# The last layer of a four-layer graph network moved from a loop of its own into the last four bodies of the main loop

### What does this kernel compute?

```python
h = jnp.maximum(_layernorm(x, axis=-1), 0.0)
x = x + _L3_gnn_ref(h, adj, L3_gnn_weight, L3_gnn_bias)

def _L3_gnn_ref(x, adj, weight, bias):
    y = jnp.einsum('nm,bmd->bnd', adj, x)
    out = jnp.einsum('bnd,do->bno', y, weight) + bias
    return out
```

### Which lines change?

The separate block of the last layer is gone (in the diff, `last` stands once for each engine: SyncE, VectorE, GpSimd, ScalarE, TensorE). Group c's sums are placed at side place `LAST_PLACES[c]`, counted from body 14 in nines; its statistics three places earlier, its rows two earlier, its product, the addition to x and the store two places later. It reuses tiles of the other layers, and two of the four banks of `side_ps` for the sums and two for the product. The rows' low part is now GpSimd's. The bias comes by TensorE: a row of ones (one partition) times the bias's high and low fp16 parts, two matmuls of 512 columns per half group, that start the accumulation of the product.

```diff
+LAST_BODY = GROUPS - 2
+LAST_PLACES = [2, 4, 6, 8, 10, 12, 14, 16, 18, 19, 20, 21, 22, 23, 25, 31]
...
-            step(dve.tensor_copy(k.conv_bias[:, 0, :], rows[:, ROWS["conv_bias"], :]))
+            split_of(k.conv_bias[:, HI, :], k.conv_bias[:, LO, :], rows[0:1, ROWS["conv_bias"], :])
+            step(dve.memset(k.ones[:], 1.0))
...
+class Last:
+
+    def __init__(self, body, place):
+        def at(p):
+            return [At(0, c) for c in range(GROUPS) if LAST_PLACES[c] == p]
+        p = (body - LAST_BODY) * 9 + place
+        self.stats, self.rows, self.sums, self.out = at(p + 3), at(p + 2), at(p), at(p - 2)
 
...
+        conv_full = y
+        conv_rows = [att_rows[:].rearrange("p a c b f -> p a (c b f)").rearrange("p a (b f) -> p a b f", b=GROUP), wh]
+        conv_aT = [att_hT, kT[0]]
+        sum_ps = side_ps[:, 2:4, :]
+        last_ps = side_ps[:, 0:2, :].rearrange("p c t -> p (c t)").rearrange("p (b f) -> p b f", b=GROUP)
...
+                tail = isinstance(g.index, int) and g.index >= LAST_BODY
+                self.last = [Last(g.index, place) if tail else None for place in range(8)]
+                self.last += [Last(g.index - 1, 8) if tail else None]
+                self.ending = Last(g.index, 8) if tail else None
...
+            def last(now, place):
+                if now.last[place]:
+                    for at in now.last[place].out:
+                        sp.wait_ge(conv_x_ready, (at.index + 1) * 2)
+                        sp.dma_start(dram["out"].rearrange("b n d -> n b d")[:, group(at.index), :],
+                                     k.x[:, group(at.index), :]).then_inc(stored, 16)
...
+            def last(now, place):
+                if not now.last[place]:
+                    return
+                for at in now.last[place].stats:
+                    dve.wait_ge(x_done, (at.index + 1) * CHUNKS)
+                    if at.index > 0:
+                        dve.wait_ge(conv.moments_ready, at.index * GROUP)
+                    for b in range(GROUP):
+                        stats(conv, at, b)
+                    moments(conv, at)
+                for at in now.last[place].out:
+                    for i in range(2):
+                        dve.wait_ge(conv_y_ready, at.index * 2 + i + 1)
+                        xh = k.x[:, bass.ds(at.index * GROUP + 2 * i, 2), :]
+                        dve.tensor_tensor(xh, xh, last_ps[:, 2 * i:2 * i + 2, :], ALU.add).then_inc(conv_x_ready, 1)
+                for at in now.last[place].sums:
+                    for c in range(CHUNKS):
+                        dve.wait_ge(conv_a_hi, at.index * CHUNKS + c + 1)
+                        dve.tensor_tensor(conv_aT[at.parity][:, LO, c, :], sum_ps[:, c, :], conv_aT[at.parity][:, HI, c, :],
+                                          ALU.subtract).then_inc(conv_a_lo, 1)
 
...
+            def last(now, place):
+                if not now.last[place]:
+                    return
+                for at in now.last[place].rows:
+                    pool.wait_ge(conv.rows_hi, at.index + 1)
+                    pool.tensor_tensor(conv_rows[at.parity][:, LO], conv_full[:], conv_rows[at.parity][:, HI],
+                                       ALU.subtract).then_inc(conv.rows_lo, 1)
+                for at in now.last[place].stats:
+                    rstd(conv, at)
...
+            def last(now, place):
+                if not now.last[place]:
+                    return
+                for at in now.last[place].sums:
+                    if at.index == 0:
+                        act.wait_ge(v_ready, GROUPS * 2)
+                        act.wait_ge(scores_ready, GRAPHS)
+                    if at.index > 1:
+                        act.wait_ge(conv_y_ready, (at.index - 1) * 2)
+                    for c in range(CHUNKS):
+                        act.wait_ge(conv_a_ready, at.index * CHUNKS + c + 1)
+                        act.copy(conv_aT[at.parity][:, HI, c, :], sum_ps[:, c, :]).then_inc(conv_a_hi, 1)
+                for at in now.last[place].rows:
+                    act.wait_ge(conv.rstd_step, (at.index + 1) * 4)
+                    if at.index == 0:
+                        act.wait_ge(gat_done, GROUPS)
+                        act.wait_ge(mixed_in, GROUPS * 2)
+                        act.wait_ge(att_hT_in, GROUPS * HT_DMAS)
+                    act.wait_ge(conv.rows_lo, at.index)
+                    for b in range(GROUP):
+                        act.activation(conv_full[:, b, :], k.x[:, at.index * GROUP + b, :], ACT.Relu,
+                                       scale=conv.rstd[:, b:b + 1], bias=conv.neg_mean[:, b:b + 1]).then_inc(conv.full_ready, 1)
+                    act.wait_ge(conv.full_ready, (at.index + 1) * GROUP)
+                    if at.index > 1:
+                        act.wait_ge(conv_a_ready, (at.index - 1) * CHUNKS)
+                    act.copy(conv_rows[at.parity][:, HI], conv_full[:]).then_inc(conv.rows_hi, 1)
...
             def mix_and_close(now, i):
+                if now.late and 0 < i < 4 and now.last[0]:
+                    pe.wait_ge(conv_x_ready, 2 * sum(len(now.last[p].out) for p in range(2 * i + 1)))
                 if now.now:
...
+            def last(now, work, place):
+                for at in work.out:
+                    pe.wait_ge(conv_x_ready, at.index * 2)
+                    if now.late:
+                        i = (place - 1) // 2
+                        pe.wait_ge(mixed_ready, now.mixing(min(i, 1)).n + 1)
+                        pe.wait_ge(x_ready, now.closing(i).n + 1)
+                    for i in range(2):
+                        for m in (HI, LO):
+                            pe.matmul(last_ps[:, 2 * i:2 * i + 2, :], k.ones[:], k.conv_bias[:, m:m + 1, :].broadcast_to([1, 2, FEATURES]),
+                                      start=m == HI, stop=False, skip_group_check=True)
+                    pe.wait_ge(conv_a_lo, (at.index + 1) * CHUNKS)
+                    for b in range(GROUP):
+                        last = product(pe, last_ps[:, b, :], lambda a, c: conv_aT[at.parity][:, a, c, nodes(b)],
+                                       lambda m, c: k.w[:, m, SPLIT["conv"] + c, :], start=False, loose=True)
+                        if b % 2:
+                            last.then_inc(conv_y_ready, 1)
+                for at in work.sums:
+                    pe.wait_ge(conv.rows_lo, at.index + 1)
+                    pe.wait_ge(conv_a_lo, at.index * CHUNKS)
+                    pe.wait_ge(masked, GRAPHS * 2)
+                    for c in range(CHUNKS):
+                        for b in range(GROUP):
+                            last = product(pe, sum_ps[:, c, nodes(b)], lambda a, i: conv_rows[at.parity][:, a, b, half(c)],
+                                           lambda m, i: k.adjT[:, m, :], chunks=1)
+                        last.then_inc(conv_a_ready, 1)
...
                         elif p % 2 == 1 or p == 8:
                             others(now, p // 2)
+                        work = now.last[p] if p < 8 else now.ending
+                        if work:
+                            last(now, work, p)
...
-def conv_layer(nc, sem, dram, k):
...
-            conv_bias = sb("conv_bias", [P, 1, FEATURES])
+            conv_bias = sb("conv_bias", [1, 2, FEATURES], F16)
+            ones = sb("ones", [1, P], F16)
...
-        for layer in (graph_layers, conv_layer):
-            layer(nc, sem, dram, k)
+        graph_layers(nc, sem, dram, k)
```

More of the change, by code:

```diff
@@ L316, in graph_layers @@
             settled = sem("mid_settled")
-        gat, att, gru = Norm("gat"), Norm("att"), Norm("gru")
+        gat, att, gru, conv = Norm("gat"), Norm("att"), Norm("gru"), Norm("conv")
         streams = [Stream(j) for j in range(2)]
@@ L386, in graph_layers @@
         x_done = sem("gru_x_done")
+        conv_full = y
[3 more added lines that the diff above has]
+        last_ps = side_ps[:, 0:2, :].rearrange("p c t -> p (c t)").rearrange("p (b f) -> p b f", b=GROUP)
+        conv_a_ready = sem("conv_a_ready")
+        conv_a_hi = sem("conv_a_hi")
+        conv_a_lo = sem("conv_a_lo")
+        conv_y_ready = sem("conv_y_ready")
+        conv_x_ready = sem("conv_x_ready")
+        stored = sem("conv_stored")
         gat_hT_in = sem("gat_hT_in")
@@ L608, in body @@
                     turn_state(now.before[1])
+                for place in range(-1, 3):
+                    last(now, place)
                 if now.load:
@@ L625, in body @@
                     turn_prob(now.scored(2))
+                for place in range(3, 8):
+                    last(now, place)
             pipeline(sp, body)
+            sp.wait_ge(stored, GROUPS * 16)
         @block.vector
@@ L857, in body @@
                     renew(before)
+                last(now, -1)
                 if now.scored(0):
@@ L864, in body @@
                     finish(now.ended)
+                last(now, 0)
                 others(now, 0)
+                last(now, 1)
                 if now.start:
```

(56 more changed lines are left out.)

### What did one profiled run look like?

The page is one execution under the profiler, slowest core; times in us unless marked ns, Lnnn a source line. Parts: engine busy times, 40 slices in busy tenths (PEclk is TensorE's granted clock), DMA queues, the critical chain, the costliest instruction groups (busy, mean ns, idle before and its releaser), DMA issues. The chain is left out here.

```text
span 1387.2 us, 29776 instructions
## 1 busy us (share of the span) xinstructions
PE 1165.3 (84%) x10214; PEld 687.3 (50%) x10214; DVE 934.6 (67%) x2743; ACT 936.6 (68%) x1931; POOL 874.6 (63%) x843
## 2 busy tenths in 40 slices
PE   0346678699999999989999999998999999985676
PEld 0233444455555555555555555555555555442565
DVE  6356765668686768677777686868576665442897
ACT  1356777686868686868786868686777774542664
POOL 3233554677676767776868676767576675432685
PEclk9977779899999999999999999999999999997799
DMA  4223455444445545454545564443343252100123
GB/s 142 57 65 77 101 97 104 88 92 85 92 85 93 85 83 92 86 78 84 96 83 97 83 99 80 86 82 66 73 85 70 54 104 53 32 16 16 46 91 106
DMA packets 372609, 111.14 MB, mean 80 GB/s; under 512 B 352112, under 2 KB 372336, under 8 KB 372464
## 3 DMA queue, kind: packets, MB, share of 16 engines
q1 hardware_dynamic: 372464, 109.29, 41.2%
HBM read 12.79 MB, written 8.39 MB: 15 GB/s over the span
## 5 line engine op out<-in xcount | busy, mean ns | idle before, releaser
L61 PE MATMUL mid_gate_ps<-mid_aT,w_split 128*128 128x512 f16 x1152 | 259.4, 379 | 6.7 <-ACT mid_r L1157 6.7
L61 PEld LDWEIGHTS mid_gate_ps<-mid_aT,w_split 128*128 128x128 f16 x1152 | 109.2, 98 | 142.9 <-ACT mid_r L1157 14.8
L980 POOL TENSOR_TENSOR mid_prob<-mid_score,mid_prob 128x512 f16<-128x512 f32 x128 | 167.5, 1328 | 12.2 <-ACT mid_prob L1197 12.2
L941 POOL TENSOR_TENSOR mid_rh<-mid_r,mid_rh 128x512 f16<-128x512 f32 x96 | 109.6, 1162 | 97.6 <-ACT mid_rh L1163 97.6
L1188 ACT ACTIVATE mid_score<-mid_score,mid_row_min 128x128 f32<-128x128 f32 x512 | 160.4, 392 | 7.5 <-DVE mid_row_min L756 7.5
L930 POOL TENSOR_TENSOR mid_new<-mid_new,mid_h 128x512 f32<-128x512 f32 x96 | 121.3, 1281 | 68.7 <-ACT mid_new L1142 68.5
L756 DVE CUSTOM_DVE_ANT_0 mid_score<-mid_side_ps,mask_bias 128x128 f32<-128x128 f32 x512 | 113.8, 284 | 34.8 <-issue 17.9
L61 PE MATMUL mid_a_ps<-mid_aT,w_split 128*128 128x512 f16 x576 | 132.4, 379 | 3.8 <-DVE x_res L745 3.8
L61 PE MATMUL mid_a_ps<-mid_rh,w_split 128*128 128x512 f16 x576 | 132.3, 379 | 1.0 <-POOL mid_rh L941 0.8
L61 PE MATMUL mid_gate_ps<-mid_hT,w_split 128*128 128x512 f16 x576 | 132.9, 380 | 0.1
L935 POOL TENSOR_TENSOR mid_hT<-mid_h,mid_hT 128x512 f16<-128x512 f32 x64 | 72.7, 1157 | 88.3 <-ACT mid_hT L1152 88.3
(11 more groups left out here) (163 smaller groups left out, 2657.5 us busy)
## 6 DMA issues: line engine op xcount, KB each, us to landing
x_res<-in_x SPq DMA_DIRECT2D x16, 512.0 KB, 4.7
out<-x_res SPq DMA_DIRECT2D x16, 512.0 KB, 2.9
raw_weights<-in_weights SPq DMA_DIRECT2D x1, 3328.0 KB, 16.5
mid_probT<-mid_prob SPq DMA_TRANSPOSE x64, 4.5
mid_mixedT<-mid_mixed_split SPq DMA_TRANSPOSE x64, 2.8
rows<-in_rows SPq DMA_DIRECT2D x1, 512.0 KB, 4.1
mid_rows<-mid_hT SPq DMA_TRANSPOSE x32, 4.7
raw_weights<-in_weights SPq DMA_DIRECT2D x1, 256.0 KB, 2.8
```

The lines of the kernel that those rows point to most:

```text
L61: last = pe.matmul(out, stationary(a, c), moving(b, c), start=start and c == 0 and n == 0, stop=stop and c == chunks - 1 and n == len(PART ...
L941: pool.tensor_tensor(rh[:, LO, c, :], r[:, c, :], rh[:, HI, c, :], ALU.subtract).then_inc(rh_lo, 1)
L980: pool.tensor_tensor(prob[x.parity][:, LO, heads(h), :], score[x.parity][:, heads(h), :], prob[x.parity][:, HI, heads(h), :], ALU.subtract ...
```

### How fast was the old version?

| | before |
|---|---|
| time, median of 3 runs | 1389.52 us (1388.35 to 1391.27) |
| profiled execution, time and span | 1389.01 us, span 1387.2 us |
| PE, DVE, ACT, POOL busy | 1165.3, 934.6, 936.6, 874.6 us |
| last layer's statistics, mean of one of 4 a group (L227, L231) | 411 ns, 158 ns |
| its normalisation, one of 4 a group (L1741) | 589 ns |
| its rows' high copy (L1754), low part (L1706), one a group | 1046 ns, 1504 ns |
| its sums' high copy (L1749), low part (L1703), 2 a group | 570 ns, 681 ns |
| its bias addition (L1728), one a group | 2366 ns |

### What did the forecast say?

TensorE was taken to bound the loop's last bodies, GpSimd's chain the separate last layer. Loop end 1278.4 us plus 62 net body growth, 3 waits and 25 tail gave 1368 us; the prediction was 1369 us, range 1356 to 1384.

### Did it help?

New time over old: 1.0134, so slower.

The changed kernel takes 1408.22 us (median of 4 runs, 1406.51 to 1411.19) against 1390.05 us beside it: a ratio of 1.0134, 95% interval 1.0113 to 1.0155 (the ratio is worked out from all single runs; the quotient of the two medians is 1.0131). It is slower by 18 us, where 20 us less was forecast.

What follows compares the result with a forecast made beforehand.

Steps and rivals of the forecast that it cites:

- The separate stretch goes, apart from the last group's tail of about 25 us: After the loop: the last layer's separate 108.8 us stretch disappears; only the last group's tail, about 25 us, stays unhidden.
- 15 groups bring 15 x 5.1 = 77 us of TensorE work: Last bodies: each group's sums (1.5 us), product (2.7 us) and bias matmuls (0.9 us) add 77 us of TensorE work.
- About 15 of 17.3 us of idle time take some of that work: TensorE from 1230 us on: idle time, mostly the transpose wait, absorbs about 15 us, so bodies grow by 62 us net.
- 3 us for waits where the new pieces stand in a step's chain: Last bodies: extra ScalarE, VectorE and GpSimd pieces in a recurrent step's chain add 3 us of waits.
- The sum: Whole kernel: loop end at 1278.4 us, plus 62 of body growth, 3 of waits and 25 of tail, gives 1368 us.
- The strongest way to slower, 1418 us: Last bodies: sums' copies and subtractions, 2.5 us a group, delay each step and no idle fills; slower had chance 0.09.

### Why was the prediction wrong?

**The main cause.** The change is slower because, in the bodies that took in the last layer, GpSimd's fixed order puts a piece of the last layer, the low part of its rows, ahead of the low part of the recurrent step's reset state, while ScalarE's order delivers that piece's input later than the step's. Three times (in the first and third slot of the first of the four bodies and the second slot of the next) TensorE waited 5.7 to 6.6 us, 18.6 us together, and ran the matmuls behind each wait at about half the clock, some 7 us more. With nothing changed but GpSimd's order in three places the kernel took 1388.11 us, ratio 0.9976 (0.9962 to 0.9990) to the kernel before, instead of 1408.22 us and 1.0134. By the ratios that is 22 us, more than the whole loss of 18 us. It explains the loss, and not the whole miss: the kernel with the order mended is still 19 us over the forecast of 1369 us. Its trace shows further new waits (below), which no run removed, so their cause is read from the timeline.

Step by step:

- *The separate stretch goes, apart from the last group's tail of about 25 us.* Right in kind; the tail was 20.3 us, 4.7 us less than put down. It was added up from the old ending, in which the product of the group before it (2.8 us and a wait of 0.9 us) ran between the last group's sums and its product; that is no longer there. The guess that TensorE's clock falls was right: after 11.0 us of idle time the granted clock was 0.50 and the 24 matmuls of the sums took 2.74 us instead of 1.50 us.
- *15 groups bring 15 x 5.1 = 77 us of TensorE work.* The pieces were right: a group's bias, product and sums began 1.0, 2.6 and 1.3 us apart at full clock. The rows show 84.4 us busy for them because some ran at a slower clock. All TensorE busy time in these bodies grew by 89.3 us, 12 us over the forecast's 77 us.
- *About 15 of 17.3 us of idle time take some of that work.* This came out nearly as said. The waits that the kernel before had there for the state's transpose, the end of the step and the addition to x made 17.7 us in all; 4.0 us of them were left, and the longest, 11.3 us, was gone: the matmuls of three groups' products and sums stand in its place.
- *3 us for waits where the new pieces stand in a step's chain.* This step failed. The new waits made some 32 us, and so TensorE's idle time from 1110 us on rose from 20.7 to 39.5 us instead of falling. The largest part is the cause above: 18.6 us of waits for the reset state, and 7 us more for the slow matmuls behind them. Three other kinds make 13 us. One wait of 5.2 us and one of 4.7 us stand on the last layer's own chain (sums, copy, subtraction, product, addition to x), in the third body, where the groups follow each other place by place: TensorE's sums for one group began at 1320.08 us, as VectorE ended the low part of the sums of the group before (1318.70 us plus 1.28 us), which came in its order behind the statistics and the addition of other groups. The waits for the reset gate on ScalarE rose from 1.2 to 4.4 us. The longest of these, 3.9 us, has the shape of the main cause: ScalarE normalised and copied the last layer's rows (1281.15 to 1284.3 us) ahead of the gate. It stayed at 3.9 us with GpSimd's order mended. That these orders on VectorE and ScalarE cause the waits was read from the timeline and not tried. With GpSimd's order mended the idle time was 23.5 us, still more than before.
- *The sum.* 1278.4 + 62 + 3 + 25 = 1368 us. The bodies ended at 1386.5 us instead of 1343.4 us, 43 us later: 34 us of idle time more than the forecast left (39.5 us against 20.7 - 15 = 5.7 us), and 12 us of busy time more, less the 3 us allowed for waits. The term that was too small is the 3 us. The tail gave 5 us back.
- *The strongest way to slower, 1418 us.* The kind was right (a piece of the last layer in the fixed order ahead of the step's own), but the piece was not: it was the rows' low part on GpSimd, not the sums' copies and subtractions. That 1418 us lies near the measured 1408 us is in part luck: it charged 2.5 us in each of 15 groups and left all idle time unfilled, where the trace has three long waits and a filled transpose wait. It deserved more than a chance of 0.09, since the code showed the order: `last(now, 0)`, `last(now, 3)` and `last(now, 6)` stand behind `update(step)` on ScalarE and ahead of `rh_low(step)` on GpSimd.

The bias on TensorE was no gain either. Without its four matmuls a group the kernel took 1396.2 us with the order as changed, and 1373.54 us with the order mended: 12 and 14.5 us for an addition that GpSimd did before in 2.4 us a group. Before, it was on the path: 11 of these additions, 25 us together, stand in the chain that ended last in the separate stretch. In the new bodies GpSimd is busy for only 140.1 of 276.5 us, so it might have had room for them; no run put them there. The net of the move itself is small. With GpSimd's order mended, the bodies grow by 83.1 us (251.5 against 168.4 us) and the stretch behind shrinks by 88.6 us (20.2 against 108.8 us), 5.5 us in the profiled executions and 3.5 us between the medians.

The Trainium skill says in "TensorE: Matmul & The Clock Gate", in the table of specifications at its head, that TensorE may pull weight loads ahead, while the queues of ScalarE, VectorE and GpSimd are strictly first in, first out. The trace agrees for GpSimd: it stood idle for 9.4 us ahead of the last layer's rows, although the input of the piece behind them, the reset state's low part, was ready for 5.3 us of that time. The same page, section "Part 1: The HAM clock gate", gives a clock of 1.2 GHz after idle time and 2.4 GHz in sustained work. The trace agrees: a granted clock of 0.52 behind a wait of 5.67 us, and 5.06 us for 12 matmuls that take 2.75 us at a granted clock of 1.00.

### What carries over to other kernels?

When work is moved into idle places of a pipeline whose engines run in a fixed order, compare for each new piece the order on the engine that produces its input with the order on the engine that consumes it. If the producer delivers the input of the new piece late, and the consumer has the new piece ahead of a critical one, the critical piece waits with it. Putting the filler behind the critical piece returned 22 us here, net of 3.9 us of waits elsewhere (1.5 us for the rows, 2.4 us for the reset gate). And count moved matmuls in full where the engine is full: TensorE was 96% busy in the kernel before (57.6 of 60 us, 1170 to 1230 us), so 84 us of new work bought the removal of 88 us of separate stretch. There, work added to TensorE for convenience, like the bias, costs nearly its full time (12 to 14.5 of 16 us).

### What was unexpected of the hardware?

Each wait of 5.7 to 6.6 us cost 2.2 to 2.6 us on top, since the 12 matmuls behind it took 4.95 to 5.30 us instead of 2.75 us. With two thirds of the last layer's matmuls left out, the granted clock of the bodies from 1110 us on fell to 0.87 from 0.93, which took back part of the saving. And the bias's matmuls, with a single partition of contraction, took about as long as full ones: 1.03 us for 4 of 512 columns, against 2.75 us for 12 of the same width with 128 partitions (0.26 and 0.23 us each).
